# Relative attention on eight cores: negated maxima written to their row by ScalarE, output tiles turned by blocks on VectorE

**Profiler page.** How to read it: one execution, slowest core, us unless ns; L and a number is a source line. 1 busy time by engine, 2 the same in 40 slices (tenths; PEclk the granted TensorE clock), 3 DMA queues, 4 the chain that set the end, 5 groups by cost and what they waited for, 6 DMA issues and landing times.

```text
span 88.2 us, 4151 instructions; the slowest of 8 cores (87.2 to 88.2 us)
## 1 busy us (share of the span) xinstructions
PE 73.8 (84%) x1671; PEld 48.5 (55%) x1671; DVE 57.0 (65%) x122; ACT 53.9 (61%) x74; POOL 50.6 (57%) x52
## 2 busy tenths in 40 slices
PE   2998978889679989998889999888989878898430
PEld 1333544444256875677667577656657656767310
DVE  3187579997999786868898668898756631200230
ACT  2317797399777578676667694484634667764200
POOL 6970244999999999999979829998000000000000
PEclk9999999999995799999999999999999999999998
DMA  0728014585230000000000000000000000110001
GB/s 0 212 41 255 14 59 110 161 199 177 50 86 8 0 0 8 0 7 0 8 4 7 1 7 0 12 0 0 7 1 7 0 8 0 51 46 0 0 0 30
DMA packets 4161, 3.48 MB, mean 39 GB/s; under 512 B 816, under 2 KB 4016, under 8 KB 4144
## 3 DMA queue, kind: packets, MB, share of 16 engines
q1 hardware_dynamic: 3104, 2.30, 9.7%
q10 hardware_dynamic: 1040, 0.93, 4.0%
HBM read 2.23 MB, written 0.98 MB: 36 GB/s over the span
## 4 chain that ended last, share of the span: by engine, by line
PE 51%; DVE 22%; issue 14%; ACT 5%; DMA 4%; DVEq 1%; ACTq 0%
PE ps L492 13%; DVE mcol L737 13%; PE ps L400 8%; PE ps L465 5%; PE ps L418 5%; PE ps L478 4%; DMA ew<-early 4%; PE ps L453 3%; ACT prob L829 2%; DVE mrow L657 2%; PE ps L536 2%; DVE oT L669 2%; PE ps L556 1%; PE ps L522 1%; PE ps L568 1%
## 5 line engine op out<-in xcount | busy, mean ns | idle before, releaser
L737 DVE TENSOR_REDUCE mcol<-ps 128x1 f16<-128x512 f32 x64 | 41.2, 686 | 9.5 <-PE ps L418 9.1
L829 ACT ACTIVATE prob<-ps 128x1024 f32<-128x1024 f32 x32 | 32.4, 1025 | 18.3 <-PE ps L478 11.4
L492 PE MATMUL ps<-prob,vrow 128*16 128x128 f32 x512 | 17.5, 273 | 0.8 <-ACT prob L829 0.5
L276 POOL TENSOR_TENSOR bq<-bqc,m4h 128x512 f16<-128x512 f16 x16 | 16.1, 1033 | 0.0
L400 PE MATMUL ps<-kh,bd 64*128 64x24 f16 (+32 forms) x126 | 13.1, 281 | 2.6 <-DVE mcol L737 2.3
L492 PEld LDWEIGHTS ps<-prob,vrow 128*16 128x16 f32 x512 | 12.5, 97 | 2.6 <-issue 1.6
L542 PE MATMUL ps<-idle 128*128 128x512 f16 x25 | 8.1, 475 | 1.6 <-DVE idle L677 1.6
L366 POOL TENSOR_TENSOR relu<-relu 128x1024 f32<-128x1024 f32 (+2 forms) x6 | 8.7, 1454 | 1.2 <-POOL relu L362 0.5
L796 ACT ACTIVATE relu<-s_in,lw 128x256 f32<-128x256 f32 x16 | 8.9, 592 | 0.0
L465 PE MATMUL ps<-qbd,kst 64*128 64x64 f16 x224 | 8.5, 195 | 0.3 <-PE ps L465 0.3
L269 POOL TENSOR_TENSOR bd<-qnh,m8h 128x512 f16<-128x512 f16 x7 | 7.2, 1034 | 2.1 <-DVE bd L269 2.1
(11 more groups left out here) (86 smaller groups left out, 71.0 us busy)
## 6 DMA issues: line engine op xcount, KB each, us to landing
lw<-late SPq DMA_DIRECT2D x1, 440.0 KB, 4.3
base<-x SPq DMA_DIRECT2D x2, 128.0 KB, 3.4
qbd<-q_heads_hi SPq DMA_DIRECT2D x8, 32.0 KB
kst<-keys_hi ACTq DMA_DIRECT2D x4, 64.0 KB, 2.4
qbd<-mrow SPq DMA_DIRECT2D x16, 1.0 KB
out<-base SPq DMA_DIRECT2D x4, 64.0 KB, 1.6
traw<-toep_raw SPq DMA_DIRECT2D x1, 224.0 KB, 3.0
ew<-early ACTq DMA_DIRECT2D x1, 203.5 KB, 3.3
```

The lines of the kernel that those rows point to most:

```text
L276: return op(to[:, b0:b1], frm.unsqueeze(3).broadcast_to(shape), m4h[:].unsqueeze(1).unsqueeze(1).broadcast_to(shape), ALU.mult)
L492: m = nc.tensor.matmul(ps_o[32 * (h % 4):32 * (h % 4) + VW, h // 4 * P:(h // 4 + 1) * P], vrow[:, rt, h], prob[:, lt % 2, rt, :, h], start ...
L737: nc.vector.tensor_reduce(mcol[:, k // GC, u % 2, s, u // 2:u // 2 + 1], ps[:, PLAN["max", 2 * k + n][0]], AX_X, ALU.max, negate=True).the ...
L829: nc.scalar.activation(dst, src, ACT.Exp, scale=SCALE).then_inc(e_done, 1)
```

**Old kernel.**

- time, median of 3 runs: 89.77 us (89.44 to 90.18)
- time of the profiled execution: 89.86 us
- its span on the slowest core: 88.2 us (cores 87.2 to 88.2)
- TensorE busy, whole span / 50 to 60 us: 84% / 9.44 of 10 us
- VectorE busy, whole span / 50 to 60 us: 65% / 8.45 of 10 us
- ScalarE busy, whole span / 50 to 60 us: 61% / 6.11 of 10 us
- GpSimd busy: 57%, over by 62 us
- granted TensorE clock: 1.00, but 0.76 from 25 to 32 us
- chain that ended last: TensorE 51%, VectorE 22%, issue 14%, ScalarE 5%

**Reference program.**

```python
xn = layernorm(x)                                   # x: 8 x 512 x 128, one 512 x 128 a core
q, k, v = (heads(xn @ W.T + b) for W, b in ((Wq, bq), (Wk, bk), (Wv, bv)))   # 16 heads of 8
dist = clip(arange(L)[None] - arange(L)[:, None], -64, 8) + 64
rel = einsum('bhld,lrd->bhlr', q, dist_emb[dist])   # relative positions, 73 embeddings
p = softmax((q @ k.T + rel) / sqrt(8))
attn = merge(p @ v) @ Wo.T + bo
s = xn @ Win + bin_                                 # 128 -> 64
g = sum(relu(s[..., None] * W1 + b1) * W2, -1) + b2 # 16 inner values for each of 64
out = x + attn + g @ Wout + bout
```

**Patch.**

- The negated maxima of a chunk are turned by eight matmuls with one column each, to partition 0 for one group of heads and partition 32 for the other. ScalarE copies each of the two rows (1 x 512) straight to its row of `qbd`. `mrow`, its VectorE copy and its DMAs are gone. The row of `qbd` moves from 48 to 32 in each half, and the third part of the queries moves by one row.
- The row of the last chunk is made at step 32, not 31.
- The second pass works six steps behind, not seven.
- A finished tile is turned on VectorE, in blocks of 32 x 32: one transpose from PSUM, reciprocal, product, one transpose of the product. The four plus one transposes on TensorE and the ScalarE copy are gone. The rows of Wo are reordered to fit, and the output matmul of the first three tiles comes two steps after the reciprocal.
- The bias of the values goes through Wo once (one matmul, a ScalarE copy) and is added to the rows that GpSimd adds to `base`.

```diff
-MROW = 3 * 2 * D
+MROW = 2 * 2 * D
+def part_row(g, a):
+    return 64 * g + 2 * D * a + (1 if 2 * D * a >= MROW else 0)
 RBEG = GQ + RIGHT
...
-AHEAD = 7
+AHEAD = 6
 VSTEP = AHEAD + LT + 1
-SUMS, TURN, OUT = range(3)
+BLOCKS, NORM, OUT = range(3)
 def events():
...
-        ev += [(done, SUMS, lt), (done + 1, TURN, lt), (done + 2, OUT, lt)]
+        ev += [(done - 1, BLOCKS, lt), (done, NORM, lt), (done + (2 if lt < LT - 1 else 1), OUT, lt)]
     return ev
...
-    if k == NPAIR - 1:
-        return NCH - 1
-    return k // GC - 1 if k % GC == 0 and GC <= k < NPAIR else None
+    return k // GC - 1 if k % GC == 0 and 0 < k <= NPAIR else None
 def ring_banks(k):
...
     user, plan = {}, {}
-    for k in range(NPAIR):
-        for who in [("max", 2 * k), ("max", 2 * k + 1)] + ([("row", row_chunk(k))] if row_chunk(k) is not None else []):
+    for k in range(NPAIR + 1):
...
-                for c in range(NCH):
-                    if c == 1:
-                        sp.wait_ge(d_k2[0], 16)
-                        load_keys(sp, 0, 0, TA, TW, d_kst2)
-                        load_keys(sp, 2, 0, TA, TW, d_kst2)
-                        sp.wait_ge(d_k2[1], 16)
-                        load_keys(sp, 1, 1, TA, TW, d_kst2)
-                    sp.wait_ge(w_free, c + 1)
-                    for u in range(2):
-                        dst = bass.AP(qbd, MROW * 8 * L + CH * c + 2 * GQ * u, [[64 * 8 * L, 2], [L, HG], [1, 2 * GQ]])
-                        src = bass.AP(mrow, (u * 2 + c % 2) * 2 * P, [[2 * 4 * P, 2], [2 * GQ, HG], [1, 2 * GQ]])
-                        sp.dma_start(dst, src).then_inc(d_m[c % 2], 16)
+                sp.wait_ge(d_k2[0], 16)
+                load_keys(sp, 0, 0, TA, TW, d_kst2)
+                load_keys(sp, 2, 0, TA, TW, d_kst2)
+                sp.wait_ge(d_k2[1], 16)
+                load_keys(sp, 1, 1, TA, TW, d_kst2)
                 for n in range(LT):
-                    sp.wait_ge(o_ev, 3 * max(n, 2) + 3)
+                    sp.wait_ge(o_ev, max(n, 2) + 1)
                     sp.dma_start(out[n * P:(n + 1) * P], base[:, n]).then_inc(d_out, 16)
                 sp.wait_ge(d_out, 16 * LT)
...
+                nc.gpsimd.tensor_copy(bvb[:], col(COL_BV).broadcast_to([P, P])).then_inc(c_bvb, 1)
...
+                        pool.wait_ge(c_bvo, 1)
+                        nc.gpsimd.tensor_tensor(rows[:], rows[:], bvo[:], ALU.add).then_inc(c_rows, 1)
+                        pool.wait_ge(c_rows, 2)
...
-                        pe.wait_ge(a_free if what == "max" else w_free, n + 1)
+                        if what == "max":
+                            pe.wait_ge(a_free, n + 1)
+                        else:
+                            pe.wait_ge(c_row, 2 * n + 2)
...
-                            pe.wait_ge(d_m[c % 2], 16 * 2 * (c // 2 + 1))
+                            pe.wait_ge(c_row, 2 * (c + 1))
                             pe.wait_ge(c_bqp, 2 * (SPREAD.index(c) + 1))
...
-                            pe.wait_ge(o_ev, 3 * lt)
+                            pe.wait_ge(o_ev, lt)
...
                     bank, before = PLAN["row", c]
                     wait_bank(before)
                     pe.wait_ge(a_free, 2 * GC * (c + 1))
-                    for n in range(2):
-                        m = nc.tensor.matmul(ps[0:GC, bank, n * P:(n + 1) * P], mcol[:, c, n].rearrange("p s u -> p (s u)"), ident16[:],
-                                             start=(n == 0), stop=True, skip_group_check=True)
+                    for u in range(GC):
+                        for s in range(2):
+                            m = nc.tensor.matmul(ps[32 * s:32 * s + 1, bank, u * P:(u + 1) * P], mcol[:, c, s, u:u + 1], ident16[:],
+                                                 start=(u == 0), stop=True, skip_group_check=True, tile_position=(0, 32 * s))
                     m.then_inc(w_full, 1)
                 def event(what, i):
-                    to = event_bank(what, i)
+                    to = out_bank(i)
                     def mlp(n):
                         o = L_WOUT + n // 2 * H
-                        nc.tensor.matmul(to[:, n * P:(n + 1) * P], gT[:, n % 2 * P:(n % 2 + 1) * P], lw[:, o:o + H],
-                                         start=(n == 0), stop=(n < 2), skip_group_check=True)
-                    if what == SUMS:
-                        for qd in range(4):
-                            if qd == 0:
-                                pe.wait_ge(o_free, i + 1)
-                            if qd == 2 and i == LT - 1:
-                                pe.wait_ge(o_free, i + 2)
-                            m = nc.tensor.transpose(to[:, qd * P:(qd + 1) * P], osb[:, qd * P:(qd + 1) * P], ident)
-                    if what == TURN:
-                        if i == LT - 1:
-                            nc.tensor.matmul(event_bank(OUT, i)[:, out_cols(i)], gT[:, i % 2 * P:(i % 2 + 1) * P],
-                                             lw[:, L_WOUT + H:L_WOUT + 2 * H], start=True, stop=False, skip_group_check=True)
-                        pe.wait_ge(o_ev, 3 * i + 1)
-                        m = nc.tensor.transpose(to[:, 0:P], onorm[:].rearrange("p h d -> p (h d)"), ident)
+                        nc.tensor.matmul(to[:, out_cols(n) if n == LT - 1 else slice(n * P, (n + 1) * P)], gT[:, n % 2 * P:(n % 2 + 1) * P], lw[:, o:o + H],
+                                         start=(n in (0, LT - 1)), stop=(n < 2), skip_group_check=True)
+                    if what == NORM and i == LT - 1:
+                        mlp(i)
                     if what == OUT:
-                        pe.wait_ge(o_ev, 3 * i + 2)
                         if i == 2:
                             pe.wait_ge(g_step, NG)
+                            pe.wait_ge(c_blk, i + 1)
                             for n in (0, 1, 2):
                                 mlp(n)
-                        m = nc.tensor.matmul(to[:, out_cols(i)], oT[:], lw[:, L_WO:L_WO + H], start=(i < 2), stop=True, skip_group_check=True)
-                    m.then_inc(o_full, 1)
+                        pe.wait_ge(c_oT, i + 1)
+                        nc.tensor.matmul(to[:, out_cols(i)], oT[:], lw[:, L_WO:L_WO + H], start=(i < 2), stop=True,
+                                         skip_group_check=True).then_inc(o_full, 1)
                 def keep_busy(n, bank, cols=L):
...
+                        pe.wait_ge(c_bvo, 1)
...
-                        if row_chunk(k) is not None and k < NPAIR - 1:
-                            row(row_chunk(k))
+                    if row_chunk(k) is not None:
+                        row(row_chunk(k))
...
-                    if k == NPAIR - 1:
-                        row(NCH - 1)
...
+                            pe.wait_ge(c_bvb, 1)
+                            pe.wait_ge(c_bqc, 4)
+                            nc.tensor.matmul(ps_b[:, 3, 0:H], bvb[:], lw[:, L_WO:L_WO + H], start=True, stop=True).then_inc(bvo_full, 1)
                     for step, what, n in EVENTS:
                         if step == k:
                             event(what, n)
             @block.vector
             def _(dve):
-                def row(c):
-                    dve.wait_ge(w_full, c + 1)
-                    if c >= 2:
-                        dve.wait_ge(d_m[c % 2], 16 * 2 * (c // 2))
-                    src = ps[0:GC, PLAN["row", c][0], 0:2 * P]
-                    nc.vector.tensor_copy(mrow[:, c % 2].rearrange("m (h x j) -> m x h j", h=HG, j=J),
-                                          src.rearrange("m (x h j) -> m x h j", h=HG, j=J)).then_inc(w_free, 1)
                 def event(what, i):
-                    dve.wait_ge(o_full, 3 * i + 1 + what)
-                    to = event_bank(what, i)
-                    if what == SUMS:
-                        sums = to.rearrange("p (h i) -> p h i", h=NH)
-                        nc.vector.reciprocal(rden[:], sums[:, :, D]).then_inc(s_rec, 1)
+                    if what == BLOCKS:
+                        dve.wait_ge(p_done, LT * (i + 1))
+                        nc.vector.transpose(oblk[:].rearrange("p b c -> p (b c)"), ps_o).then_inc(c_blk, 1)
+                    if what == NORM:
+                        dve.wait_ge(c_blk, i + 1)
+                        nc.vector.reciprocal(rden[:], oblk[:, :, D]).then_inc(s_rec, 1)
                         dve.wait_ge(s_rec, i + 1)
-                        nc.vector.tensor_tensor(onorm[:], sums[:, :, 0:D], rden[:].unsqueeze(2).broadcast_to([P, NH, D]), ALU.mult).then_inc(o_ev, 1)
-                    if what == TURN:
-                        nc.vector.tensor_scalar(oT[:], to[:, 0:P], col(COL_BV), None, ALU.add).then_inc(o_ev, 1)
+                        shape = [P, LT, P // 32, D]
+                        nc.vector.tensor_tensor(onorm[:].rearrange("p b a d -> p a b d"), oblk[:, :, 0:D].rearrange("p (a b) d -> p a b d", a=LT),
```

(63 more changed lines are left out.)

**After the run.** Slower: a run takes 8.5% more time than it did.

The kernel became slower: the ratio to the kernel before is 1.085 (95% interval 1.077 to 1.093). It takes 97.4 us, and the kernel before takes 89.7 us in the same series (89.9 to 90.1 us in the later ones). The spans of the cores, 87.2 to 88.2 us before, now spread from 88.4 to 95.8 us. Times and ratios leave out disturbed runs, those well above the kernel's fastest or with one die behind at a lower clock (two of four here; with them the median is 98.3 us).

The account below looks back on a forecast made before the run. It took the interior as bound by TensorE, held up once every four steps by VectorE. From 89.8 us it took 1.0 (interior), 1.2 (third tile) and 1.3 (end), start even: 86.3 us, range 84.3 to 88.6.

Parts of the forecast that it names:

- The end: From last value matmul to end of last addition: new chain 2.75 us against 4.0 us, 1.3 us less.
- the product that normalizes a tile: VectorE's product in the last tile's chain, priced at 0.30 us; no wait counted in the first tiles.
- the start of the second pass: First scores: a step earlier but behind more ScalarE work, counted as even.
- the rows: ScalarE's sixteen row copies, 0.6 us each, 1.2 us a chunk: hold TensorE up to 0.5 us in some chunks.
- The interior: Middle steps: 1 us faster, mostly TensorE's fp32 transposes that go; ScalarE's copies and small matmuls eat most of VectorE's gain.
- The rival that the prediction named: Rows on ScalarE stall TensorE 1 us in each of eight chunks, first scores lose 1 us: 90.8 us; slower by over 1% 0.09.
- Around the third tile: Turns that held the scores leave TensorE, against a last row waiting behind an exponential: net 1.2 us faster.

**Why the prediction was wrong.**

It forecast 86.3 us with 81% for faster, and the kernel takes 97.4 us, 8.5% more than before. The end was right; three terms in front of it were not: the product that normalizes a tile, the start of the second pass, and the rows.

**The main cause was not in it.** It priced the product that normalizes a tile at 0.30 us, from a row of the kernel before, and only in the last tile's chain; a wait of the product in the first tiles was put at nothing, without a reason. That row belonged to a product whose one input was in PSUM. The change puts both in SBUF, and while GpSimd runs an instruction that reads SBUF the product waits for its end: 0.29 us became 2.65 to 3.74 us in the first tile on six of eight cores, and 2.42 us in the second tile on three. VectorE's reductions stand behind it, TensorE waited 3.1 to 4.2 us for a bank on the six, and on the slowest core the granted clock was 0.58 and then 0.50 for the 6 us after that. With the reciprocals moved to PSUM, and one wait of TensorE moved with them, the product takes 0.29 us everywhere and the kernel takes 92.0 us (ratio 1.026 instead of 1.085). That is 5.9 of the 8.5%.

Where the rest lies can be counted by VectorE's reductions, 64 of them in each kernel (profiled executions, means over the eight cores, us):

| kernel | 24th reduction ends at | 64th ends at | from there to the last value matmul | from there to the last addition |
|---|---|---|---|---|
| before | 31.4 | 69.0 | 12.2 | 4.1 |
| changed | 34.3 | 78.1 | 10.3 | 3.0 |
| changed, reciprocals in PSUM | 34.2 | 74.2 | 10.1 | 3.0 |
| before, with the new turning, reciprocals in PSUM | 31.8 | 69.7 | 11.4 | 3.0 |

**The start was counted as even, and it cost 2.4 us.** The prediction said that the first scores come a step earlier but behind more ScalarE work, and put nothing down for it. The last two kernels of the table turn their tiles alike and differ in the rows and the number of steps: at the 24th reduction, before any tile is turned, the one with the new rows is 2.4 us behind. Core 0 of it, timeline:

```profile
21.48 1.17 ACT L802 CAST qbd<-ps 1x512 f16<-1x512 f32 x2
...
23.31 2.08 ACT L791 ACTIVATE relu<-s_in,lw 128x256 f32<-128x256 f32 x4
25.29 1.92 ACT L829 ACTIVATE prob<-ps 128x1024 f32<-128x1024 f32 x2
...
26.44 0.40 PE L458 MATMUL ps<-qbd,kst 64*128 64x128 f16 x8 [1.53 <-ACT prob L829]
```

and core 0 of the kernel before:

```profile
24.75 1.94 ACT L829 ACTIVATE prob<-ps 128x1024 f32<-128x1024 f32 x2 [1.10 <-PE ps L453]
```

Before, ScalarE waited 1.1 us for the first scores (0.9 to 1.2 us on the eight cores). With the new rows (here with the reciprocals in PSUM) it comes to its first exponential without a pause, and TensorE waits for it, 1.2 to 1.5 us on all eight cores. The granted clock from 26 to 32 us was then 0.61 to 0.72 on seven of eight cores, where it was 1.00 on seven of eight before; but the core that kept 1.00 was hardly earlier at the 24th reduction (34.0 us), so the lower clock does not explain the loss. With seven steps instead of six and the new rows the 24th reduction ends at 32.9 us: about half of the 2.4 us goes with the step less.

**The interior was forecast 1 us faster, and the rows make it slower.** The prediction said that ScalarE's copies would eat most of what VectorE's copies had cost. They cost more. Between the 24th and the 64th reduction the same two kernels differ by another 2.1 us, over five chunks; against the sum the shorter last stretch (10.1 us and not 11.4, one unit of scores less) gives back 1.3, and 3.2 us are left. In time the two kernels take 1.026 and 0.989 of the kernel before, a factor of 1.037 or 3.3 us, and with the old turning the rows cost 4.6%. Leaving out one of the two copies in each chunk gave back 2.3 us. A copy of one partition takes 0.574 us, nearly as long as one of all 128 (0.585 us), and the price of 0.6 us was right; what was wrong is what it delays. The copies stand in ScalarE's order before the next exponential, and the chunk's scores stand behind them. The DMAs that they replaced held neither engine. The rival that the prediction named, a stall of 1 us in each of eight chunks and 1 us at the first scores, had the right mechanism, though its sum does not hold: 8 + 1 us on top of the forecast of 86.3 make 95.3 us, not 90.8. By the counts above it is about 0.4 us in a chunk of the interior and 2.4 us at the start.

**The end of the kernel was right.** The chain behind the last value matmul was forecast at 2.75 us and takes 3.0, against 4.0 before; the miss is the output matmul, two records of together 0.47 us and not 0.24.

**Around the third tile 1.2 us were forecast, and 0.8 came.** The turning on VectorE alone, with its reciprocals in PSUM, is 1.1% or 1.0 us faster than the kernel before. By the table its last stretch is 0.8 us shorter (11.4 against 12.2 us, around the third tile) and its end 1.1 us, and it comes to the last reduction 0.7 us later. The prediction read the row of 74.9 us as the first scores after the transposes of 71.2 us; the same timeline has scores of 0.40 us at 71.81 and 73.01 us too, so they were held less than it says. In the first two tiles the transposes taken from TensorE gave nothing that can be seen: their VectorE work (0.71 + 0.24 + 0.29 + 0.31 us a tile) stands among the reductions that TensorE waits for. Part of the 0.7 us is one core that ran from 26 to 32 us at a clock of 0.50.

**What is settled and what is not.** The products' waits are measured by one small edit: 5.9 of the 8.5%. The 2.6% that stay are what the new turning gives (0.989, measured alone) and what the rows with their six steps take; the factor of 1.037 for these is the quotient of two runs, not a run of its own, and it is uncertain by some 1% to either side. Left open is what makes up the part of the start's 2.4 us that is not the wait of 1.2 to 1.5 us, and how the 2.1 us of the interior are divided between the eight matmuls, the copies and the bank that a row holds. Seven steps instead of six did not mend it; that took 95.3 us, 3.3 us more than six, and on six of eight cores at a clock of 0.72 to 0.86 near the end.

**What to carry to other kernels.**

When a two-input instruction of VectorE has its last input moved from PSUM to SBUF, its old duration no longer holds: look at what GpSimd runs at that time, and keep one of the two inputs in PSUM if GpSimd reads SBUF all through the stage. A short instruction that waits is paid by all that stands behind it in its engine's order, and here by TensorE's clock too. A copy on an engine with idle time on average is free only if neither the next link of the critical loop stands behind it in that engine nor its reader comes soon: here a short copy on VectorE and a DMA were the cheaper path. And look at the start of a stage by itself: here ScalarE's wait of 1.1 us for TensorE became a wait of TensorE for ScalarE, of 1.2 to 1.5 us.

**What the runs showed of the hardware.**

- A VectorE product of 128 elements a partition with both inputs in SBUF took 0.29 us with GpSimd idle and up to 3.74 us when a GpSimd product had started 0.01 us before it. With one input in PSUM it took 0.29 us under the same instruction. Beside a GpSimd product VectorE's transpose from SBUF to SBUF took 0.31 us, as it did alone.
- It is a race. In one execution the first product took 0.31 us on core 7 (0.12 us ahead of GpSimd), 0.75 us on core 3 and 3.74 us on core 5, and the spans of these cores were 90.1, 88.4 and 93.4 us. Spans that spread after a change, where they agreed before, can point to such a race; with seven steps they spread too (90.5 to 93.6 us), with no long product and by the clock.
- ScalarE's copy of 1 x 512 elements (fp32 to fp16) took 0.574 us, and of 128 x 512 (fp32 to fp32, in the kernel before) 0.585 us.
